# The edge walk's messages on VectorE: two operations of two tiles in place of one operation of four tiles

## The chip, the cores and the metric

The kernel runs on one core of one Trainium2 chip. The metric is the time of one execution in device microseconds; the time given for a kernel is the median over its runs.

## What is computed

The input is a graph of 6250 nodes with 256 features each and 200000 edges (`src`, `dst`, sorted by `dst`). A graph attention layer comes first, then a mixture of experts with its own attention router. The change lies in the attention layer, whose core is, cut to what matters:

```python
q, k, v = x @ Wq + bq, x @ Wk + bk, x @ Wv + bv           # each 6250 x 8 heads x 32
logits = einsum('ehd,ehd->eh', q[dst], k[src]) / sqrt(32)
seg_max = segment_max(logits, dst)
expv = exp(logits - seg_max[dst])
denom = segment_sum(expv, dst)
agg = segment_sum((expv / denom[dst])[:, :, None] * v[src], dst)
out = agg + (x @ Wskip + bskip)
y = x + gelu(out); y = layernorm(y) * gamma + beta
```

After it follow a residual addition, a second attention over 131072 other edges that yields scores for four experts, and the two best experts of each node.

## The kernel before

The kernel is written engine by engine: each engine has its own instruction stream, and semaphores (`ok["..."]`) order them. It has stages that follow each other: `prepare` (normalisation, the four products, a sort of the router's edges on VectorE), `attend` (the edge walk, where the change is), `node_update`, `route_experts` and `route_gates`.

**The walk.** Edges lie in tiles of 128 (one edge per partition) and four tiles make a group (`G = 4`); there are 391 groups. Nodes lie in 49 windows of 128. A turn handles one group against one window; a table worked out on the chip says which (`g_tab`, `w_tab`), so a group that straddles two windows has two turns. There are 439 turns. The loop is unrolled 144 turns deep, so that one line of the code stands for many instructions.

**Gathers.** GpSimd (L740) fetches the key and value rows of each tile's sources from device memory with one indirect DMA per tile (128 rows of 2 KB) into `KV`, a ring of 8 groups. Before it overwrites a group's place it waits for the count `ok["msg"]` to reach the last turn that used the group (L737), so it runs up to 8 groups ahead.

**One turn on VectorE** (`body`, L848), with the turn that each step works for: the maximum over tiles `tile_max` (L801, turn s), `seg_max` (L790, s+1), a running maximum by scan (L797, s+2), the new node maximum `m_new` (L810, s), the messages `msg` (L833, s-1), the rescaling of the running sums in `agg_ps` (L828, s-1), `m_fall` (L815, s), the products `prod` of keys and queries (L841, s+4), their sum to logits `lg` (L845, s+4), and the kept maximum (L819, s). VectorE works through this list in order; a wait holds up all that stands behind it.

**The messages.** `msg` is a ring of two tiles [128, 4, 8, 33]: for each of 4 tiles and 8 heads 32 values and, in the 33rd place, the weight that ScalarE put there (`weights`, L914, an exponential). L833 multiplies the 32 values of `KV` by that weight, broadcast along the 32. Both inputs lie in the on-chip memory SBUF.

**Around it.** TensorE's `sums` (L1008) multiply each tile of messages by its one-hot matrix and add to `agg_ps`; they wait for `msg`, for `scaled` (L828) and for `oh32` (L918). ScalarE's `keep_sums` (L891) then copies `agg_ps` to `acc`, and L828 of the next turn waits for that copy. TensorE's order in a turn is: `turn_logits` (L970, L972), `differences` (L979, L981), `maxima` (L995 to L1000, for which L801 waits), `queries` (L961), `sums` (L1008), `turn` (L951). SyncE issues two loads per turn (L754, L756).

Of the kernel before, what the change touches and what calls it, by code (L numbers as in the profile page):

```python
# [22 lines left out]
ALU = mybir.AluOpType  # L23
# [3 lines left out]
P = 128  # L27
N, D = 6250, 256
# [3 lines left out]
HEADS = 8  # L32
DH = D // HEADS
HW = DH + 1
E = 200000
G = 4
# [9 lines left out]
KVR = 8  # L46
# [47 lines left out]
def bc(ap, shape):  # L94
    return ap.broadcast_to(shape)
# [562 lines left out]
def attend(nc, k):  # L658
# [8 lines left out]
    with ExitStack() as ctx:  # L667
# [17 lines left out]
        msg = [sb(f"msg{i}", [P, G, HEADS, HW], F32) for i in range(2)]  # L685
        KV = sb("KV", [P, KVR * G, 2 * D], F32)
# [10 lines left out]
        ok = {n: nc.alloc_semaphore(f"at_{n}") for n in names}  # L697
# [22 lines left out]
        def ring(s, n):  # L720
            return (s.v if isinstance(s.base, int) else s.offset) % n

        def load(eng, tab, s, hi):
            return eng.value_load(tab[0:1, bass.ds(s.v, 1)], min_val=0, max_val=hi)

        with nc.Block() as block:
# [40 lines left out]
            def _(v):  # L767
                groups, windows = {}, {}

                def group(s):  # L770
                    if s.offset not in groups:
                        groups[s.offset] = load(v, k.g_tab, s, NT - G)
                    return groups[s.offset]
# [10 lines left out]
                def tiles(s):  # L784
                    return bass.ds(group(s) & (KVR * G - G), G)
# [44 lines left out]
                def message(s):  # L830
                    v.wait_ge(ok["p"], s.v + 1)
                    m = msg[ring(s, 2)]
                    v.tensor_tensor(m[:, :, :, 0:DH], KV[:, tiles(s), D:2 * D].rearrange("p t (h d) -> p t h d", d=DH),  # L833
                                    bc(m[:, :, :, DH:HW], [P, G, HEADS, DH]), ALU.mult).then_inc(ok["msg"], 1)

                def product(s):
                    v.wait_ge(ok["tiles"], group(s) + G)
# [10 lines left out]
                def body(s, last):  # L848
                    if there(s):
                        tile_maxima(s)  # L850
                    if there(s + 1):
                        segment_max(s + 1)
                    if there(s + 2):
                        scan(s + 2)
                    if there(s):
                        raise_max(s)
                    if there(s + (-1)):
                        message(s + (-1))
                        scale_sums(s + (-1))
                    if there(s):  # L860
                        fall(s)
                    product(s + 4)
                    if there(s) and not last:
                        window(s + 1)
                    logits(s + 4)
                    if there(s):
                        keep_max(s)
                    if there(s) and not last:
                        group(s + 5)
# [4 lines left out]
                walk(v, body, 4, enter)  # L874
                enter()
                message(LAST)
                scale_sums(LAST)

# [961 lines left out]
```

## Time and profile before

| | us |
|---|---|
| median of three runs | 6026.1 |
| the three runs | 6003.67, 6047.68, 6026.1 |
| the profiled execution, own time | 6072.03 |
| its span, first to last instruction | 6070.2 |

The profile is one execution on the one core, so no core is slower than another; the mean granted TensorE clock is 0.783. A stretch's share of busy time is an average over unlike stages, so the rows further down are taken from the walk where one needs them. "Idle" is the time in which an engine stood still just before an instruction, with what ended it: "remote" and "issue" are ends that the trace does not put down to an instruction it shows.

### The profile page before, as it was taken

To read this page: it belongs to the slowest core of one execution; us is meant where nothing else is said; L and a number is where in the kernel's file an instruction comes from. 1 tells how busy PE (TensorE), PEld (TensorE's weight loads), DVE (VectorE), ACT (ScalarE), POOL (GpSimd) and SP (SyncE) were. 2 spreads that over 40 slices of the span, in tenths; PEclk is the share of its full clock that TensorE was granted. 3 is DMA by queue.
4 is the path that set the end of the run, shared out by engine and by line. 5 is a ranking of instruction groups with operands and counts; after the bars stand their busy time and mean duration, and the time that the engine had idled before them with its cause. 6 is when DMAs were issued, how large, how long until landed. Compare 5 with 4: busy or idle time off the path is not lost. (4 is left out here: it accounts for less than half of the span.)

```text
span 6070.2 us, 106026 instructions
## 1 busy us (share of the span) xinstructions
PE 4019.9 (66%) x26108; PEld 2798.7 (46%) x26109; DVE 3462.9 (57%) x9273; ACT 2551.0 (42%) x6256; POOL 2623.5 (43%) x2719
## 2 busy tenths in 40 slices
PE   7857777777777777777777774346566665565540
PEld 3335555555555555555555553323333333333330
DVE  8946666666666665666666668524444444444347
ACT  4435545544445544544455545323333333333320
POOL 3244444444444444444444441354444444444540
PEclk9978788887787888778888886568777778787765
DMA  6455555555555555555555554211111111110116
GB/s 213 145 159 150 161 156 150 151 156 151 146 158 146 160 152 150 149 154 153 153 156 152 160 158 156 64 12 21 18 21 18 21 18 21 18 21 18 22 18 254
DMA packets 367688, 676.86 MB, mean 112 GB/s; under 512 B 70294, under 2 KB 240482, under 8 KB 367074
## 3 DMA queue, kind: packets, MB, share of 16 engines
q0 software_dynamic: 157888, 420.64, 26.2%
q1 hardware_dynamic: 183106, 223.48, 11.4%
q10 hardware_dynamic: 26080, 25.70, 1.4%
q8 instruction: 245, 4.01, 0.3%
q14 instruction: 369, 3.02, 0.2%
HBM read 582.00 MB, written 87.58 MB: 110 GB/s over the span
## 5 line engine op out<-in xcount | busy, mean ns | idle before, releaser
L740 POOL DMA_INDIRECT KV<-kv_d,src_i x1564 | 1516.3, 970 | 1788.5 <-DVE msg L833 1342.3
L1384 POOL DMA_INDIRECT re_src<-src_tab_d,rsrc x1024 | 974.4, 952 | 1021.8 <-SPq L1394 711.4
L1008 PE MATMUL agg_ps<-msg,oh 128*128 128x264 f32 x3512 | 1148.8, 473 | 337.7 <-issue 326.3
L1008 PEld LDWEIGHTS agg_ps<-msg,oh 128*128 128x128 f32 x3512 | 800.1, 239 | 603.4 <-issue 434.3
L961 PE MATMUL Q<-q,ohT 128*128 128x256 bf16 x5328 | 841.2, 309 | 219.6 <-issue 218.4
L1592 PE MATMUL ex_y_ps<-ex_w,ex_hid 128*112 128x256 f32 x1792 | 562.2, 455 | 213.2 <-issue 211.4
L961 PEld LDWEIGHTS Q<-q,ohT 128*128 128x128 bf16 x5328 | 539.9, 108 | 345.5 <-issue 244.6
L891 ACT COPY acc<-agg_ps 128x264 f32 x439 | 166.4, 379 | 1219.4 <-remote 767.0
L1511 ACT COPY re_ohT<-re_ohT_ps 128x1024 bf16<-128x1024 bf16 x179 | 181.1, 1012 | 1142.4 <-remote 966.3
L903 ACT ACTIVATE square<-iota_b,off 128x128 bf16<-128x128 bf16 x1784 | 569.4, 392 | 0.3
L841 DVE TENSOR_TENSOR prod<-KV,Q 128x1024 f32<-128x1024 f32 x443 | 536.4, 1211 | 48.1 <-remote 43.0
L833 DVE TENSOR_TENSOR msg<-KV,msg 128x1024 f32<-128x1024 f32 x439 | 531.4, 1211 | 55.2 <-ACT msg L914 45.2
L828 DVE TENSOR_TENSOR agg_ps<-agg_ps,fac 128x264 f32<-128x264 f32 x439 | 191.0, 435 | 647.1 <-ACT acc L891 423.8
L845 DVE TENSOR_REDUCE lg<-prod 128x32 f32<-128x1024 f32 x443 | 540.5, 1220 | 15.1
L1592 PEld LDWEIGHTS ex_y_ps<-ex_w,ex_hid 128*112 128x112 f32 x1792 | 362.9, 213 | 334.4 <-issue 262.3
L1580 PE MATMUL ex_h<-acc,ex_w 128*128 (+1 forms) x896 | 453.4, 633 | 13.8 <-issue 9.7
L910 ACT COPY ohT<-ohT_ps 128x512 bf16<-128x512 bf16 x445 | 253.2, 569 | 273.5 <-remote 230.9
L801 DVE TENSOR_REDUCE tile_max<-turned_ps 128x8 f32<-128x32 f32 x439 | 82.8, 189 | 495.4 <-remote 488.7
L1461 DVE TENSOR_TENSOR ex_y<-ex_y_ps,ex_b 112x256 f32<-112x256 f32 x224 | 89.5, 417 | 480.6 <-PE ex_y_ps L1592 248.7
L1571 PE MATMUL re_agg<-re_split,re_oh 128*128 128x60 bf16 x1408 | 83.9, 201 | 413.5 <-issue 300.5
L906 ACT ACTIVATE oh<-square,one 128x512 bf16<-128x512 bf16 x446 | 321.9, 722 | 14.5
L1554 PE MATMUL re_ohT_ps<-ident_b,re_oh 128*128 128x128 bf16 x1432 | 142.6, 250 | 222.5 <-issue 137.2
(262 smaller groups left out, 6266.0 us busy)
## 6 DMA issues: line engine op xcount, KB each, us to landing
q<-q_d SPq DMA_DIRECT2D x446, 192.0 KB
y_d<-ex_y ACTq DMA_DIRECT2D x56, 448.0 KB
rg_ye<-y_d SPq DMA_DIRECT2D x7, 3584.0 KB, 11.8
KV<-kv_d,src_i POOLq DMA_INDIRECT x1564
nu_xs<-xs_d SPq DMA_DIRECT2D x7, 2688.0 KB, 11.9
re_src<-src_tab_d,rsrc POOLq DMA_INDIRECT x1024
kv_d<-pr_kv SPq DMA_DIRECT2D x49, 256.0 KB, 2.2
xs_d<-pr_xs SPq DMA_DIRECT2D x49, 256.0 KB, 2.3
```

Source lines behind the costliest of these rows:

```text
L740: pool.indirect_dma_start(out=KV[:, t % (KVR * G), :], out_offset=None, in_=k.kv_d, in_offset=bass.IndirectOffsetOnAxis(ap=k.src_i[:, t:t ...
L833: v.tensor_tensor(m[:, :, :, 0:DH], KV[:, tiles(s), D:2 * D].rearrange("p t (h d) -> p t h d", d=DH), bc(m[:, :, :, DH:HW], [P, G, HEADS, ...
L841: v.tensor_tensor(prod[:, :, :], KV[:, tiles(s), 0:D], Q[ring(s, 2)][:, :, :], ALU.mult).then_inc(ok["prod"], 1)
L845: v.reduce_sum(lg[s.slot][:, :], prod[:, :, :].rearrange("p t (h d) -> p (t h) d", d=DH), AX.X).then_inc(ok["lg"], 1)
L903: q = act.activation(square[:, t, :], k.iota_b[:, :], ACT.Square, bias=off[s.slot][:, t:t + 1])
L906: act.activation(oh[ring(s, OHR)][:, :, :], square[:, :, :], ACT.Relu, bias=k.one[:, :], scale=-1.0).then_inc(ok["oh"], 1)
L910: act.copy(ohT[ring(s, OHR)][:, :, :], ohT_ps[:, :, :]).then_inc(ok["ohT"], 1)
L961: m = pe.matmul(Q[ring(s, 2)][:, t, :], ohT[ring(s, OHR)][:, t, :], q3[s.slot][:, c * D:(c + 1) * D], start=(c == 0), stop=(c == 2))
L1008: m = pe.matmul(agg_ps[:, 0:HEADS * HW], oh32[ring(s, 2)][:, t, :], msg[ring(s, 2)][:, t, :, :].rearrange("p h e -> p (h e)"), start=False ...
L1384: pool.indirect_dma_start(out=gs[:, t % (RING * RG), :], out_offset=None, in_=k.src_tab_d, in_offset=bass.IndirectOffsetOnAxis(ap=k.rsrc[: ...
L1580: m = pe.matmul(h_ps[f % 2][:, 0:UN], k.w1_sb[:, u.at % NE, c, f * P:(f + 1) * P], k.xT[:, bass.ds(u.block, 1), c, half * UN:(half + 1) * ...
L1592: m = pe.matmul(y_ps[w % 2][0:YN, 0:D], hid[u.at % 2][:, f, w * YN:(w + 1) * YN], k.w2_sb[:, u.at % NE, f, :], start=(f == 0), stop=(f == ...
```

## The change

L833 multiplied all four tiles in one `tensor_tensor`. Now a loop over `a = 0, 2` does tiles `a` and `a + 1`. The second operation alone raises `ok["msg"]`. The wait for `ok["p"]` stays ahead of the first, and there is no wait between the two.

```diff
                 def message(s):
                     v.wait_ge(ok["p"], s.v + 1)
                     m = msg[ring(s, 2)]
-                    v.tensor_tensor(m[:, :, :, 0:DH], KV[:, tiles(s), D:2 * D].rearrange("p t (h d) -> p t h d", d=DH),
-                                    bc(m[:, :, :, DH:HW], [P, G, HEADS, DH]), ALU.mult).then_inc(ok["msg"], 1)
+                    for a in range(0, G, G // 2):
+                        half = v.tensor_tensor(m[:, a:a + G // 2, :, 0:DH],
+                                               KV[:, bass.ds((group(s) & (KVR * G - G)) + a, G // 2), D:2 * D].rearrange("p t (h d) -> p t h d", d=DH),
+                                               bc(m[:, a:a + G // 2, :, DH:HW], [P, G // 2, HEADS, DH]), ALU.mult)
+                    half.then_inc(ok["msg"], 1)
```

The list of VectorE's instructions around the messages of one turn inside the loop, before (REGISTER_ALU, TENSOR_LOAD and ISA are instructions of its sequencer that fetch and work out addresses; a wait stands in brackets):

```order
L810 SCALAR_TENSOR_TENSOR m_new<-tile_max,m_all 128x8
L724 REGISTER_ALU [waits at_p]
L724 TENSOR_LOAD g_tab
L724 ISA x2
L833 REGISTER_ALU
L833 ISA
L833 TENSOR_TENSOR msg<-KV,msg 128x32x32
L828 TENSOR_TENSOR agg_ps<-agg_ps,fac 128x264 [waits at_acc,at_fac]
L815 TENSOR_TENSOR m_fall<-m_new,m_all 128x8 [waits at_m_new]
```

And the same turn in the changed kernel, whose lines below the change stand three further down:

```order
L810 SCALAR_TENSOR_TENSOR m_new<-tile_max,m_all 128x8
L724 REGISTER_ALU [waits at_p]
L724 TENSOR_LOAD g_tab
L724 ISA x2
L834 REGISTER_ALU
L834 ISA
L834 TENSOR_TENSOR msg<-KV,msg 128x16x32
L834 ISA
L834 TENSOR_TENSOR msg<-KV,msg 128x16x32
L828 TENSOR_TENSOR agg_ps<-agg_ps,fac 128x264 [waits at_acc,at_fac]
L815 TENSOR_TENSOR m_fall<-m_new,m_all 128x8 [waits at_m_new]
```

One address instruction and one operation of half the size come in, and the first operation is halved; nothing changes places, on this engine or on another.

## Rows read from the trace of the kernel before

**Rows 1.** The page's busy line: busy time, share of the span, instructions of each engine.

```profile
PE 4019.9 (66%) x26108; PEld 2798.7 (46%) x26109; DVE 3462.9 (57%) x9273; ACT 2551.0 (42%) x6256; POOL 2623.5 (43%) x2719
```

**Rows 2.** The page's costliest groups: count, busy us, mean ns, idle us before.

```profile
L740 POOL DMA_INDIRECT KV<-kv_d,src_i x1564 | 1516.3, 970 | 1788.5 <-DVE msg L833 1342.3
...
L833 DVE TENSOR_TENSOR msg<-KV,msg 128x1024 f32<-128x1024 f32 x439 | 531.4, 1211 | 55.2 <-ACT msg L914 45.2
L828 DVE TENSOR_TENSOR agg_ps<-agg_ps,fac 128x264 f32<-128x264 f32 x439 | 191.0, 435 | 647.1 <-ACT acc L891 423.8
```

**Rows 3.** Line L833 alone: duration ns min/median/max, first and last start.

```profile
L833 DVEq FUSED_REGOPS  x439: 15/64/81, 399.3 to 3683.8; - x147
L833 DVE TENSOR_TENSOR msg<-KV,msg x439: 1204/1206/1282, 399.5 to 3684.0; 128x1024 f32<-128x1024 f32 x147
```

**Rows 4.** Windows, walk and 7 us of it: busy by engine, PEclk, DMA share, GB/s.

```profile
394.00:3688.00 3294.00, 2475.93 (x18004) 1858.39 (x18001) 2064.47 (x4391) 1650.64 (x4826) 1485.64 (x1532) 0.81 0.53 152
...
2035.00:2042.00 7.00, 2.51 (x17) 1.01 (x14) 0.00 (x0) 0.00 (x0) 4.45 (x5) 0.71 0.76 219
```

**Rows 5.** Waits, 400 to 3700 us: who for whom, us, times, longest.

```profile
POOL KV L740 <- DVE msg L833: 1342.3, 228, 21.9
...
DVE tile_max L801 <- remote: 488.7, 166, 6.7
...
DVE agg_ps L828 <- ACT acc L891: 423.8, 163, 8.3
...
DVE agg_ps L828 <- issue: 222.2, 90, 6.9
```

**Rows 6.** Timeline of VectorE, 2023 to 2043 us: start, duration, line.

```profile
2023.09 0.19 DVE L801 TENSOR_REDUCE tile_max<-turned_ps 128x8 f32<-128x32 f32 x1 [2.37 <-remote]
...
2023.70 1.20 DVE L833 TENSOR_TENSOR msg<-KV,msg 128x1024 f32<-128x1024 f32 x1
2024.84 0.42 DVE L828 TENSOR_TENSOR agg_ps<-agg_ps,fac 128x264 f32<-128x264 f32 x1
...
2027.69 0.18 DVE L801 TENSOR_REDUCE tile_max<-turned_ps 128x8 f32<-128x32 f32 x1
...
2033.62 1.21 DVE L833 TENSOR_TENSOR msg<-KV,msg 128x1024 f32<-128x1024 f32 x1
2042.51 0.44 DVE L828 TENSOR_TENSOR agg_ps<-agg_ps,fac 128x264 f32<-128x264 f32 x1 [7.68 <-ACT acc L891]
```

**Rows 7.** Timeline of GpSimd, 2030 to 2048 us.

```profile
2030.27 0.95 POOL L740 DMA_INDIRECT KV<-kv_d,src_i  x1 [8.28 <-DVE msg L833]
...
2032.78 0.95 POOL L740 DMA_INDIRECT KV<-kv_d,src_i  x1 [0.30 <-issue]
2034.03 1.63 POOL L740 DMA_INDIRECT KV<-kv_d,src_i  x1 [0.31 <-issue]
...
2039.72 0.95 POOL L740 DMA_INDIRECT KV<-kv_d,src_i  x1 [0.30 <-issue]
2047.96 0.95 POOL L740 DMA_INDIRECT KV<-kv_d,src_i  x1 [7.29 <-DVE msg L833]
```

**Rows 8.** Timeline of TensorE in the same stretch, one matmul.

```profile
2036.11 0.17 PE L999 MATMUL turned_ps<-last_b,oh 128*128 x1 [0.60 <-issue]
```

**Rows 9.** Timeline of VectorE in the sort of `prepare`, operations on 512 columns.

```profile
90.21 0.69 DVE L304 TENSOR_TENSOR so_key<-so_key 128x512 f32<-128x512 f32 x1
90.82 0.69 DVE L305 TENSOR_TENSOR so_key<-so_key 128x512 f32<-128x512 f32 x1
...
92.15 1.16 DVE L305 TENSOR_TENSOR so_key<-so_key 128x512 f32<-128x512 f32 x1
```

**Rows 10.** Line L305 alone, as rows 3.

```profile
L305 DVE TENSOR_TENSOR so_key<-so_key x136: 677/685/1169, 48.5 to 324.4; 128x512 f32<-128x512 f32 x136
```

**Rows 11.** Line L740 alone, as rows 3.

```profile
L740 POOL DMA_INDIRECT KV<-kv_d,src_i x1564: 943/949/2060, 339.5 to 3638.6; - x196
```

**Rows 12.** Timeline of GpSimd in the sort, around 92 us.

```profile
91.91 0.85 POOL L268 TENSOR_TENSOR pr_resid<-pr_qf,pr_q 128x256 f32<-128x256 f32 x1 [2.88 <-ACT pr_qf L560]
```

## Prediction

> **What bounds the kernel now.** I read the page's busy line first: no engine is busy for more than 66% of the span [rows 1], so the time is made of waits and has to be looked for stage by stage. The chain that ended last is no help: it covers the last stage only and never reaches the walk. So I went to the groups and the waits of the walk. The groups give L828 647 us of idle time ahead of it and GpSimd's gathers 1516 us of work beside 1788 us of idling, with the messages (1211 ns each) named as what they waited for [rows 2]. The 439 messages start at 399.5 us and the last at 3684.0 us [rows 3]: 3284.5 us over 438 intervals, 7.50 us per turn, more than half of the kernel. VectorE is busy for 2064 of the walk's 3294 us, 63% [rows 4]. It has two long waits: ahead of L828, for ScalarE's copy of the sums (163 times, 423.8 us) or with no end shown (90 times, 222.2 us), and ahead of L801, for TensorE's `maxima` (166 times, 488.7 us) [rows 5].
>
> The timeline shows two kinds of turn, short and long. From L801 at 2023.09 to L801 at 2027.69 nothing waits once it has begun: 4.60 us, a turn at VectorE's own pace [rows 6]. In the turn whose messages start at 2033.62 the next operation, L828, comes at 2042.51 after 7.68 us of idling [rows 6]. What happens meanwhile: GpSimd issues eight gathers in a row from 2030.27 to 2039.72, about 1.25 us apart (2032.78 to 2034.03) [rows 7]; in 2035 to 2042 the DMA engines carry 219 GB/s, against 152 over the walk, and TensorE is busy for 2.51 of 7 us [rows 4], with matmuls that come singly after gaps such as 0.60 us "issue" in the middle of a group without a wait [rows 8]. `sums` and so the copy come late. GpSimd is not late itself: it waited for messages 228 times, 1342 us in all [rows 5], and it does so because the ring is full, eight groups ahead. So the long turns belong to stretches where gathers run back to back and TensorE's stream crawls, and the short ones to VectorE. A turn that is 4.60 us long asks for four gathers of 1.25 us, 5.0 us, which is why short turns cannot follow each other for long.
>
> **The change part by part.** *Two operations for one.* The sort holds the nearest row: independent operations of the same kind, 512 columns, float32, both inputs in SBUF. L305 starts 0.61 us after L304 (90.82 less 90.21) [rows 9] and takes 0.685 us at the median [rows 10]; the halves would end 1.295 us after the first began. The one operation takes 1.206 us [rows 3]. So a turn's messages cost 0.089 us more. The bounds: not below nothing, since the two halves have the columns of the one; and 2 x 0.69 - 1.206 = 0.18 us if the halves should not overlap at all. I take 0.089, as the row has shape, type and placing in common; its operands lack only the broadcast and the gaps of 33, which the one operation of before has as well at 1.206 us.
>
> The Trainium skill, "VectorE: DVE Perf Modes", section on the TRN2 errata, says that an operation that reads SBUF pays a fixed cost once, however long it is, that many small tiles pay it each time, and gives (N + 151) / 0.96 ns for a float32 addition of N columns. That is 691 ns at 512, and the trace agrees with 693 or so in its L304 and L305. Taken twice and end to end, less 1.206, it would give 0.176 us per turn by estimate; the starts 0.61 us apart say half of that.
>
> *The address instruction.* One more ISA row stands between the halves; such a one took 64 ns at the median [rows 3]. The sequencer does it while VectorE works on the first half (0.69 us), so it costs nothing; with that cover gone it would be 439 x 0.064 = 28 us.
>
> *The signal.* No wait is added. `ok["msg"]` is raised by the second half alone, so TensorE's `sums` and GpSimd see it 0.089 us later, not earlier: TensorE could start on the first two tiles, and does not. Behind the message on VectorE stand L828 and all the rest of the turn.
>
> *Where the 0.089 us lands.* In 163 + 90 = 253 turns VectorE stood idle ahead of L828, 2.55 us on the mean (646 / 253) [rows 5]: there the longer message fills idle time. 186 turns remain. In 166 turns VectorE stood idle ahead of the next L801; if these were all among the 186, only 20 turns would pass the cost on, and if none were, 186. That is 1.8 to 16.6 us. A second path leads over GpSimd: each of the 228 waits for a message [rows 5] ends 0.089 us later, so a burst of gathers, and the end of TensorE's crawl with it, could shift by as much: at most 228 x 0.089 = 20 us. These two are not added, since a long turn that is set by the burst is not one at VectorE's pace. I take 10 us, the middle of the range from nothing to 20.
>
> *The gathers.* One gain stands against it. The gather that started at 2034.03 fell into the messages of 2033.62 to 2034.83 and took 1.63 us instead of 0.95 [rows 6, 7]. It ended at 2035.66, 0.83 us after the messages. So a gather that begins within the messages waits for their end. All gathers have a mean of 970 ns [rows 2] and a median of 949 [rows 11]: 1564 x 0.021 = 33 us of such waiting at most. With two halves, a gather that begins in the first may get in at the seam, half-way, and be 0.6 us earlier. But GpSimd idles for 1342 us waiting for messages, so of these 33 us little is on any path; I count nothing and keep the 33 us as a bound for the gain.
>
> The Trainium skill, "SBUF — State Buffer", section "Who interferes with whom", has this as a rule: a VectorE instruction with two SBUF inputs contends with a GpSimd instruction that reads SBUF, and the one that comes second blocks until the first is done. The delayed gather agrees with it.
>
> **The sum.** Against the profiled execution's own 6072.0 us: 6072 + 10 = 6082. Against the median, which lies 46 us below that execution: 6026 + 10 = 6036 us, +0.2%. The three runs lie 44 us apart, and I take 1% (60 us) as what a measurement of this kernel can tell from no change; so the forecast is no change.
>
> **The rivals.** *The seam costs more than the row of the sort says (slower).* At the seam the port can pass to GpSimd, and then the second half waits. In the sort the L305 at 92.15 took 1.16 us instead of 0.69 [rows 9] because GpSimd's L268, which reads SBUF too, had begun at 91.91 and lasted 0.85 [rows 12]: 0.47 us. If in half of the turns a gather took the seam at this price, 220 x 0.47 = 103 us, with the 10 us 6139, +1.9%. It decides from 60 / 439 = 0.137 us on per turn that no wait swallows. Against it: 3.6 gathers start per turn already, and the longest of 439 messages is 1282 ns against 1206 at the median [rows 3], so a gather holds a message up by 0.08 us at most. Chance 0.07.
>
> *The seam frees the gathers (no change, a little faster).* If all 33 us went and all lay on the path: 6036 - 33 = 6003 us. For it: the delayed gather stood in the very burst in which TensorE crawled [rows 4, 7, 8]. Against: GpSimd's idle time. Chance 0.10.
>
> *The bursts come apart (faster).* If a turn of VectorE took longer than the four gathers it frees, the gathers of two groups would no longer join up, and the crawl might not start. TensorE lost about 4.5 us in 2035 to 2042 (7 less 2.51) [rows 4]; GpSimd's 228 waits against 391 groups mean some 163 bursts of two groups, so up to 163 x 4.5 = 730 us are in play. The condition is 5.0 us; the turn of 4.60 becomes 4.69. It is not met; a tenth of this would be -73 us, 5963. Chance 0.04.
>
> That the two operations are not issued as two is excluded by the list of instructions.
>
> **How the numbers follow.** No change, as summed: 0.79. Gathers freed: 0.10, also within 1%. Bursts come apart: 0.04, faster by over 1%. Seam dearer: 0.07, slower by over 1%. So 0.04, 0.89, 0.07. The likeliest is 6036. Low end: the freed gathers' 6003 less some of the spread of the runs, 5992. High end: all of 439 turns exposed at 0.089 us would be 39 us, 6065, with some of the same spread 6078; halves without any overlap, again with every turn exposed (439 x 0.18 = 79 us, 6105), are left out, since 253 waits ahead of L828 speak against that.
>
> **What would show it.** In the changed kernel's profile the message's line should hold 878 operations of 0.69 us, the second 0.61 us after the first, and an address instruction that ends before the first half does. The idle time ahead of L828 should fall by some 20 us (253 x 0.089) and not disappear. The turns without a wait should be 4.69 us. Gathers over 1.1 us should become fewer or shorter, and GpSimd's waits for messages stay near 1340 us. The walk should stay within 30 us of 3284. I would be wrong if the second halves took over 0.8 us (the seam), or if the number of eight-gather bursts changed so that the walk moved by over 60 us, in either direction.

## The result, and the profile after

| | before | after |
|---|---|---|
| median, runs side by side on one chip, us | 6045.77 (19 runs) | 6086.12 (19 runs) |
| ratio, 95% interval | | 1.0058 [1.0034, 1.0081] |
| span of the profiled execution, us | 6070.2 | 6111.9 |

The changed kernel is 40 us slower by the medians, four times the forecast's 10 us, and at 6086 us it lies 8 us above the range. Of the 50 us between it and the forecast's 6036 us, 20 are the kernel before itself, whose median over 19 runs lies that far above the median of three that I started from. The ratio is below the 1% that I took for the smallest difference a measurement tells, but with 19 runs on either side its interval excludes no change. Two of the changed kernel's 19 runs, and its profiled execution, lie over 1.5% above its fastest run and so count as slow ones: with the two its mean is 38.7 us above before's, without them 35.0.

The page of the changed kernel, busy line and the groups that answer to [rows 1, 2]:

```profile
PE 3985.6 (65%) x26108; PEld 2793.3 (46%) x26109; DVE 3485.2 (57%) x9712; ACT 2550.0 (42%) x6256; POOL 2623.4 (43%) x2719
...
L740 POOL DMA_INDIRECT KV<-kv_d,src_i x1564 | 1514.2, 968 | 1806.7 <-DVE msg L834 1342.8
...
L834 DVE TENSOR_TENSOR msg<-KV,msg 128x512 f32<-128x512 f32 x878 | 561.4, 676 | 52.9 <-ACT msg L917 43.8
...
L828 DVE TENSOR_TENSOR agg_ps<-agg_ps,fac 128x264 f32<-128x264 f32 x439 | 190.6, 434 | 612.3 <-ACT acc L894 476.3
```

VectorE has 439 operations more and is busy for 22.3 us more over the whole execution; the message's own busy time grew from 531.4 to 561.4 us, 0.068 us per turn. Idle time ahead of L828 fell by 34.8 us.

The message's line, the gathers' line and what L828 waited for (us, times), as in [rows 3, 5, 11]:

```profile
L834 DVEq FUSED_REGOPS  x878: 31/86/474, 402.0 to 3697.7; - x176
L834 DVE TENSOR_TENSOR msg<-KV,msg x878: 671/673/764, 402.2 to 3698.3; 128x512 f32<-128x512 f32 x176
```

```profile
L740 POOL DMA_INDIRECT KV<-kv_d,src_i x1564: 943/949/1839, 342.0 to 3656.8; - x196
```

```profile
  ACT acc L894: 476.3, 170
  issue: 135.3, 64
```

Two halves of 0.673 us; 234 turns with idling ahead of L828 where there were 253. VectorE's timeline shows how the halves stand (start, duration; the view joins the two):

```profile
2057.96 0.18 DVE L801 TENSOR_REDUCE tile_max<-turned_ps 128x8 f32<-128x32 f32 x1
...
2058.54 1.27 DVE L834 TENSOR_TENSOR msg<-KV,msg 128x512 f32<-128x512 f32 x2
2060.64 0.44 DVE L828 TENSOR_TENSOR agg_ps<-agg_ps,fac 128x264 f32<-128x264 f32 x1 [0.82 <-ACT acc L894]
```

The pair takes 1.27 us, so the second starts about 0.60 us after the first (1.27 less 0.67).

**Where the 41.7 us of span went.** Three rows cut the execution into stages: the first and last `tile_max` bound the walk, the first `re_off` and the last `sums` (both VectorE) bound the experts' stage in `route_experts`. Before (first and last start at the end of the times):

```profile
L801 DVE TENSOR_REDUCE tile_max<-turned_ps x439: 178/191/295, 394.0 to 3678.9; 128x8 f32<-128x32 f32 x147
```

```profile
L1413 DVE TENSOR_SCALAR re_off<-rdst,rwbase x179: 223/231/454, 3884.7 to 5929.1; 128x8 f32 x179
```

```profile
L1454 DVE TENSOR_TENSOR sums<-sums,re_agg x176: 216/217/219, 3942.1 to 5935.4; 128x60 f32 x176
```

After, where the lines below the change are numbered three higher:

```profile
L801 DVE TENSOR_REDUCE tile_max<-turned_ps x439: 176/191/276, 396.7 to 3692.7; 128x8 f32<-128x32 f32 x147
```

```profile
L1416 DVE TENSOR_SCALAR re_off<-rdst,rwbase x179: 219/231/480, 3898.0 to 5970.0; 128x8 f32 x179
```

```profile
L1457 DVE TENSOR_TENSOR sums<-sums,re_agg x176: 216/218/219, 3993.0 to 5976.3; 128x60 f32 x176
```

The walk begins 2.7 us later, takes 3296.0 us for 3284.9 (+11.1), and the experts' stage 2078.3 for 2050.7 (**+27.6**); the rest differs by 0.3. In this pair of executions two thirds of the loss lie in a stage that the diff does not touch and that begins 200 us after the last message. (The changed kernel's execution, 6113.7 us, is 28 us above its median, and that of before, 6072.0 us, 26 us above its own, so the sizes are this pair's.)

### The profile page after: what moved, and what is told of

Read it like the earlier page. It is cut to its first block and busy times, and to the rows that moved or that the text cites. A ratio compares the mean times of both kernels' runs of the same rounds, so it can differ in the third digit from the quotient of the medians.

```text
span 6111.9 us, 106904 instructions
## 1 busy us (share of the span) xinstructions
PE 3985.6 (65%) x26108; PEld 2793.3 (46%) x26109; DVE 3485.2 (57%) x9712; ACT 2550.0 (42%) x6256; POOL 2623.4 (43%) x2719
## 5 line engine op out<-in xcount | busy, mean ns | idle before, releaser
L740 POOL DMA_INDIRECT KV<-kv_d,src_i x1564 | 1514.2, 968 | 1806.7 <-DVE msg L834 1342.8
L1011 PE MATMUL agg_ps<-msg,oh 128*128 128x264 f32 x3512 | 1132.8, 466 | 366.9 <-issue 358.1
L834 DVE TENSOR_TENSOR msg<-KV,msg 128x512 f32<-128x512 f32 x878 | 561.4, 676 | 52.9 <-ACT msg L917 43.8
L848 DVE TENSOR_REDUCE lg<-prod 128x32 f32<-128x1024 f32 x443 | 540.5, 1220 | 15.8 <-DVE prod L844 0.7
L828 DVE TENSOR_TENSOR agg_ps<-agg_ps,fac 128x264 f32<-128x264 f32 x439 | 190.6, 434 | 612.3 <-ACT acc L894 476.3
L1583 PE MATMUL ex_h<-acc,ex_w 128*128 (+1 forms) x896 | 437.9, 613 | 22.1 <-issue 17.5
L801 DVE TENSOR_REDUCE tile_max<-turned_ps 128x8 f32<-128x32 f32 x439 | 83.0, 189 | 519.5 <-remote 516.3
L1574 PEld LDWEIGHTS re_agg<-re_split,re_oh 128*128 128x128 bf16 x1408 | 64.3, 105 | 600.7 <-issue 598.8
L1457 DVE TENSOR_TENSOR sums<-sums,re_agg 128x60 f32 x176 | 38.2, 217 | 510.8 <-remote 303.0
```

The costliest lines, as they stand in the source:

```text
L740: pool.indirect_dma_start(out=KV[:, t % (KVR * G), :], out_offset=None, in_=k.kv_d, in_offset=bass.IndirectOffsetOnAxis(ap=k.src_i[:, t:t ...
L834: half = v.tensor_tensor(m[:, a:a + G // 2, :, 0:DH], KV[:, bass.ds((group(s) & (KVR * G - G)) + a, G // 2), D:2 * D].rearrange("p t (h d) ...
L848: v.reduce_sum(lg[s.slot][:, :], prod[:, :, :].rearrange("p t (h d) -> p (t h) d", d=DH), AX.X).then_inc(ok["lg"], 1)
L1011: m = pe.matmul(agg_ps[:, 0:HEADS * HW], oh32[ring(s, 2)][:, t, :], msg[ring(s, 2)][:, t, :, :].rearrange("p h e -> p (h e)"), start=False ...
L1583: m = pe.matmul(h_ps[f % 2][:, 0:UN], k.w1_sb[:, u.at % NE, c, f * P:(f + 1) * P], k.xT[:, bass.ds(u.block, 1), c, half * UN:(half + 1) * ...
```

## The experiments

Two theories. **A, the walk pays:** the second operation's fixed cost, or the later signal to GpSimd, lengthens the walk. **B, the place of the code pays:** each of the 151 places where the code of a message stands has two instructions more, so all of VectorE's later code stands 302 instructions further on (2 x 128 + 46), whatever that does to its fetching. All ratios are against the kernel before, run on the same chip; s.e. is the standard error of the difference of the means, worked out from the runs. The expectations also name a theory C (chance) and a theory D (any added instruction costs), each explained where it comes in.

### The first chip: walk alone, and the change again

Three kernels end after `node_update`; the last two stages are left out, and a copy of `x2_d` is the output. `cut_before` and `cut_after` have the two kernels' walks, `cut_quarters` four operations of one tile each. `after_again` is the changed kernel, unaltered.

```diff
-                route_experts(nc, k)
-            route_gates(nc, k, b_gat, ln_gamma, ln_beta, out)
+                finish(nc, k, out)
```

```diff
-                    v.tensor_tensor(m[:, :, :, 0:DH], KV[:, tiles(s), D:2 * D].rearrange("p t (h d) -> p t h d", d=DH),
...
+                    for a in range(G):
+                        half = v.tensor_tensor(m[:, a:a + 1, :, 0:DH],
...
```

> The kernel before without its last two stages (the router's walk with the experts, and the gates): it ends after the node update and copies x2 to the output, so its output is not the reference's. Every theory expects the time at which the node update ended in the profiles, about 3880 us, and some 10 us for the copy: 3890 us. It is the base for the two cuts beside it.

> The changed kernel with the same two stages left out. Theory A (the longer message is paid in nearly every turn of the walk, 439 x 0.089 us): 39 us over the cut kernel of before. Theory B (the walk pays a quarter of it, as the two profiles show, and the rest of the difference lies in the later stages, whose instructions have moved by 302 places in VectorE's stream): 10 us over it.

> The same cut, the messages in four operations of one tile each. By the rows on 256 columns (start to start 0.336 us, 0.419 us long) a turn's messages take 3 x 0.336 + 0.419 = 1.427 us, 0.221 us more than one operation. Theory A: 439 x 0.221 = 97 us over the cut kernel of before. Theory B: a quarter of that, 25 us.

> The changed kernel once more, whole, for a second profile of it. Theory A: its walk is longer than the 3284 us of before by 30 to 45 us, the 11 us of the first profile being chance, and the experts' stage is back near 2234 us. Theory B: the walk near 3295 us again, the experts' stage near 2261 us again. Time in both cases 35 us over before.

Measured, medians: `cut_before` 3813.03 us, `cut_after` 3794.01, `cut_quarters` 3824.04 (six runs each). The means give `cut_after` -8.6 us (s.e. 11.7), or -18.5 (s.e. 7.2) if its highest run, 3849.0 us, is left out, and `cut_quarters` +11.2 (s.e. 6.6) against `cut_before`. `after_again` is at 1.0053 [1.0021, 1.0085], +30.5 us (s.e. 8.5): the loss holds on a chip on which before takes 5937.06 us, some 2% less than elsewhere. With the later stages cut off, no loss is to be seen, though 10 us more or less would not show either. The traces of this chip agree: the walk of `cut_before` is 3195.2 us and that of `after_again` 3197.7, 2.5 us more. That spoke against A as the whole.

### The second chip: the code moved, without the change

`before_shift46` has the messages of before, and 46 stores of one column each at the head of `node_update`, where VectorE waits 5.2 us for `const` anyway: the later code stands where after has it, modulo 128. `after_shift82` moves the changed kernel's later code by 82 more, 384 in all, 3 x 128. `before_again` is before; `quarters` is the whole kernel with four operations (906 instructions more, 7 x 128 + 10).

```diff
+        spare = sb("nu_spare", [P, 46], F32)
...
+                for i in range(46):
+                    v.memset(spare[:, i:i + 1], 0.0)
```

> The kernel before once more, for a second profile of it on the chip of this batch, and for the spread that the same code has against itself. Every theory: ratio 1.000 within 0.003. Theory B: its experts' stage is 20 to 30 us shorter than in the kernels whose stream is shifted by 46 places. Theory C (the stages scatter by chance and the walk pays): its experts' stage differs from theirs by chance in either direction.

> The kernel before, its messages in one operation, with 46 one-column memsets on VectorE at the start of the node update, where VectorE waits 5.2 us for constants anyway. 302 added instructions are 2 x 128 + 46, so the streams of the later stages stand as in the changed kernel if blocks of 128 instructions matter. Theory B: 20 to 30 us slower than before, all of it in the experts' stage. Theories A and C: no change, within 10 us of before.

> The changed kernel with 82 such memsets in the same place: 302 + 82 = 3 x 128, so the later stages stand as in the kernel before. Theory B: the walk's 10 us stay, the rest goes: 6 to 15 us slower than before. Theories A and C: as the changed kernel, 30 to 40 us slower than before.

> Messages in four operations of one tile, whole kernel, 0.221 us more per turn. Theory A: +97 us over before, in the walk. Theory B: some 15 to 25 us in the walk (the cut of it was 11 us over the cut of before), and in the experts' stage something between 0 and 30 us, since its streams are shifted by 906 = 7 x 128 + 10 places. Theory C: +97 us as theory A.

| | ratio [95%] | mean difference, s.e., us |
|---|---|---|
| `before_again` | 0.9989 [0.9960, 1.0019] | +1.4, 6.6 |
| `before_shift46` | 1.0026 [0.9993, 1.0059] | +16.4, 8.3 |
| `after_shift82` | 1.0028 [1.0000, 1.0055] | +15.8, 7 |
| `quarters` | 1.0033 [1.0002, 1.0064] | +23.6, 7.7 |

The ratio on record and the difference of the means weigh the runs differently and need not agree to a few us. Moving the code alone costs about half of the loss, and halves with the later code at a multiple of 128 cost the other half. Neither is settled by this batch alone. `quarters` shows how little of the longer message reaches the end: each of its operations takes 0.406 us, and if all 439 turns paid the 0.22 us on top of 1.206 it would be 97 us.

### The third chip: other places, and a longer turn

`before_shift128` and `before_shift64` are `before_shift46` with 128 and 64 stores. `shifted` has 302 stores ahead of the walk, right behind VectorE's wait for `cleared`. `memset480` puts a store of 480 columns behind each message (0.458 us, where 0.56 was expected), with 105 stores in `node_update` that fill the shift up to 256.

```diff
+                    v.memset(extra[:, :], 0.0)
```

> The kernel before with 128 one-column memsets at the start of the node update: one whole block, so the streams behind stand as in before. Theory B (a shift of the later streams by 46 places costs some 20 us in the experts' stage): within 8 us of before, what the memsets cost beyond the 5.2 us wait that covers them included. Theory D (anything but the code of before costs some 16 us, and the position has nothing to do with it): +16 us as with 46 memsets.

> The same with 64 memsets, half a block. Theory B: the experts' stage is longer than 2051 us by something like what 46 places cost, 10 to 30 us. Theory D: +16 us as well. A stage that stays at 2051 us would say that the position matters in a way that 46 hits and 64 does not, or not at all.

> The kernel before, messages in one operation, and behind them in each turn a memset of 480 columns that nobody reads: 0.56 us more of VectorE's time per turn (480 columns at 0.96 ns and 0.06 us), without a later signal for the messages. 105 memsets of one column follow the walk, so that the later streams stand as in before (151 + 105 = 256). If every turn pays, +246 us in the walk. If a quarter pays, as in the forecast's sum (10 of 39 us), +63 us. If the walk is set by the gathers and swallows the rest, under 30 us.

> The kernel before with 302 one-column memsets on VectorE ahead of the walk, in the wait of 43 us for the first products: the walk and the later stages stand 302 places further on, as behind the changed walk. Theory B: the experts' stage near 2065 us, 15 to 25 us over before, the walk as before. Theories A and C: no change.

| | ratio [95%] | mean difference, s.e., us |
|---|---|---|
| `before_shift128` | 1.0001 [0.9975, 1.0026] | -0.6, 5.7 |
| `before_shift64` | 0.9975 [0.9949, 1.0002] | -4.5, 7.4 |
| `memset480` | 0.9959 [0.9934, 0.9983] | -22.5, 6 |
| `shifted` | 1.0049 [1.0012, 1.0086] | +21.4, 8 |

A shift by 128 costs nothing although it has more stores than the one by 46: it is the place that counts, not the stores, and theory D is out. `shifted` must be read with care, as its walk begins at 404.1 us, 9 us later than the others' (394 to 397); about 12 us are left for the place. `memset480` is the surprise: 0.458 us more of VectorE's time in every turn, twice what `quarters` adds, and the kernel is faster, a gain that its expectation did not name. A is refuted in the form "VectorE's time per turn is paid by the walk".

### The fourth chip: the place once more, and a later signal

`before_early46` has the 46 stores ahead of the walk (the walk starts at 396.2 us, not late). `after_shift18` brings the changed kernel's later code to 320, 2 x 128 + 64. `ahead480` has the store of 480 columns ahead of the message, so that `ok["msg"]` comes later; `memset960` has 960 columns behind it.

> The kernel before with 46 one-column memsets on VectorE ahead of the walk, inside the 43 us wait for the first products, so that no time is added (46 x 0.066 = 3 us) and the streams stand as behind the changed walk. Theory B (position): +10 to 20 us over before, in the experts' stage. Theory C (chance, or the memsets' own time): within 6 us of before.

> The changed kernel with 18 memsets behind the walk: 302 + 18 = 2 x 128 + 64, the position at which the kernel before stood within 8 us of itself or a little faster. Theory B with a cost of the halves' own: +5 to 17 us over before. Theory A (the walk pays all): +35 us. If the halves cost nothing of their own: -10 to 0 us.

> As the memset of 480 columns behind the messages, but ahead of them: the same 0.56 us of VectorE's time per turn, and the signal for GpSimd and TensorE 0.56 us later. If the later signal is what counts (some 228 waits of GpSimd each end 0.56 us later): up to 228 x 0.56 = 128 us over before. If VectorE's time counts: the same as behind, 20 us under before. If nothing but position counts: within 8 us of before.

> A memset of 960 columns behind the messages, 1.06 us per turn: a turn without a wait is 5.66 us, clearly longer than the four gathers of 5.0 us it frees. If longer turns keep bursts apart, the gain of the 480 columns grows: 40 us or more under before. If the gain was another thing, VectorE's time now shows, between 0 and +60 us over the 480 columns.

| | ratio [95%] | mean difference, s.e., us |
|---|---|---|
| `before_early46` | 1.0018 [0.9999, 1.0037] | +13.5, 4.5 |
| `after_shift18` | 1.0013 [0.9990, 1.0035] | +11.2, 6.1 |
| `ahead480` | 0.9845 [0.9801, 0.9890] | -94, 13 |
| `memset960` | 0.9877 [0.9849, 0.9904] | -73, 6 |

`ahead480`, at 5955.6 us against 6053.14, beats both kernels, by far more than the 20 us that its expectation had as the best case. Its waits (us, times, longest) and its walk:

```profile
POOL KV L741 <- DVE msg L835: 1111.5, 199, 22.6
...
ACT acc L893 <- remote: 483.4, 103, 12.9
```

```profile
L802 DVE TENSOR_REDUCE tile_max<-turned_ps x439: 177/192/254, 394.1 to 3557.6; 128x8 f32<-128x32 f32 x147
```

```profile
L834 DVE MEMSET extra<- x439: 458/458/458, 399.8 to 3562.7; 128x480 f32 x147
```

The walk is 3163.5 us, 121 less than the 3284.9 of before's profiled execution, although every signal to GpSimd comes 0.46 us later. (Outside the first chip, the walks of the kernels with the messages of before and nothing added to a turn last 3247.5 to 3284.9 us in their profiled executions, so 84 us of the gain lie beyond their scatter.) GpSimd waited for messages for 231 us less [rows 5], and ScalarE's copy waited 483.4 us with no end shown, where the rows of before and after are:

```profile
ACT acc L891 <- remote: 767.0, 148, 10.4
```

```profile
ACT acc L894 <- remote: 740.3, 135, 14.8
```

`memset960` has 580.1 us in that row and a walk of 3208.9 us:

```profile
ACT acc L893 <- remote: 580.1, 118, 9.1
```

```profile
L802 DVE TENSOR_REDUCE tile_max<-turned_ps x439: 181/184/231, 395.1 to 3604.0; 128x8 f32<-128x32 f32 x147
```

### What the place does, as far as the traces go

In the experts' stage VectorE runs a loop of 1025 instructions. I took the time from each instruction's start to the next in four passes and kept the least, so that what stays is not a wait for another engine that happens to come late. Where the code of before stands, and with 82 more behind after, the loop's instruction 8 begins at least 1.21 us after its forerunner, and every 128th behind it, 136 to 904, at least 0.42 to 0.70 us, in all seven traces so placed; the same instructions need 0.02 to 0.34 us where the code stands elsewhere. With the code 46 on, it is 90, 218, 346 and so on to 986 (0.37 to 0.69 us), and no longer 8; 64 on, only 72, 328, 840 and 968 stand out (0.34 to 0.47). The gaps lie multiples of 128 apart and move against the code by just the 46 or 64 that it moved (8 - 46 = 90 - 128). Rows of like stores, which wait for nothing, show the same: in `before_shift128` the one gap in 128 stores comes behind the 92nd (0.34 us), in `after_shift82`, whose stores stand 302 = 2 x 128 + 46 further on, behind the 46th (0.32 us). A queue of kind "instruction" moved 369 packets and 3.02 MB before, 8192 bytes each, and its count grows with what VectorE executes: 878 instructions more make 6 packets more in the changed kernel, 2634 more make 19 in `quarters`. That a packet is 128 instructions, and that the stream can stand still where the next one is due, is the reading that fits. VectorE's timeline at the head of a pass, before:

```profile
4510.05 0.23 DVE L1413 TENSOR_SCALAR re_off<-rdst,rwbase 128x8 f32 x1 [3.62 <-issue]
4510.32 0.26 DVE L1417 TENSOR_SCALAR re_oh<-iota_b,re_off 128x128 bf16<-128x128 bf16 x1
4511.65 1.23 DVE L1417 TENSOR_SCALAR re_oh<-iota_b,re_off 128x128 bf16<-128x128 bf16 x7 [1.06 <-issue]
```

and with the code 46 on (`before_shift46`):

```profile
4514.48 0.23 DVE L1416 TENSOR_SCALAR re_off<-rdst,rwbase 128x8 f32 x1 [3.58 <-issue]
4514.75 1.44 DVE L1420 TENSOR_SCALAR re_oh<-iota_b,re_off 128x128 bf16<-128x128 bf16 x8
```

Eight like operations, none of which waits for the one before it: before, a gap of 1.06 us after the first; 46 on, none there.

The Trainium skill, "Runtime: NRT & Kernel Launch", section "Instruction fetch mechanics", says that code comes in blocks of 16 KiB, 256 instructions, and that crossing into the next is mostly hidden. Here VectorE's gaps lie 128 instructions apart, and up to 1.06 us of one is not hidden; the measurement decides.

Where the loss shows: TensorE's weight loads of `re_agg` in this stage, which use `re_split` from VectorE, idled with no end shown (us, times, longest) for

```profile
PEld re_agg L1571 <- issue: 483.3, 200, 19.9
```

before, and with the code 46 on

```profile
PEld re_agg L1574 <- issue: 547.0, 202, 22.0
```

The same two numbers for all kernels that hold this stage (the stage from rows like those above; `after_again`, at 46, has 2029.3 and 429 and is left out, as the first chip is quicker and has no trace of before in this stage to set it against):

| place of the later code | kernels | stage, us | this wait, us |
|---|---|---|---|
| 0 | before, `before_again`, `before_shift128`, `after_shift82` | 2050.7, 2050.1, 2046.9, 2039.6 | 483, 473, 461, 481 |
| 0, longer turns | `memset480`, `memset960`, `ahead480` | 2055.8, 2031.7, 2047.7 | 484, 475, 498 |
| 10 | `quarters` | 2047.1 | 471 |
| 46 | after, `before_shift46`, `before_early46`, `shifted` | 2078.3, 2057.8, 2081.3, 2063.8 | 599, 547, 592, 580 |
| 64 | `before_shift64`, `after_shift18` | 2055.1, 2060.8 | 550, 577 |

The stage is 24 us longer at 46 than at 0 on the mean (2070.3 against 2046.8 in the first row), whether the messages are halved or not, and neither the stage (2031.7 to 2055.8 at 0, 2057.8 to 2081.3 at 46) nor the wait (461 to 498 at 0, 547 to 599 at 46) overlaps. These are single executions, and the two longest stages come from executions 24 and 28 us above their kernels' medians; the 14 us by which moving the code alone lengthens the whole kernel (below) are the better size. That the place costs time is shown, and the traces put it in this stage. How it does so isn't. At 64 the wait is as long as at 46, while the stage grows by 11 us and the whole kernel's time, at -4.5 (s.e. 7.4), does not show it. Nor is it the sum of the gaps: beyond the least times of the same instructions elsewhere they add up to 3.5 us per pass at 0, 2.6 at 46 and 1.4 at 64, most where the stage is shortest. Which instruction is held up may count more than for how long; that is not tested.

## Why the prediction was wrong, step by step

**The step that failed is the sum**, "6072 + 10": it took the walk for the whole effect and carried no term for the stages behind it. The working noted one more operation and one more address instruction per turn and asked only what they do in the turn; that 151 copies of them move all the later code by 302 places was not asked. Moved by 46 (modulo 128) and otherwise untouched, the kernel of before pays +16.4, +13.5 and, less the late start, about +12 us, some 14 us together (s.e. 3.5). The range has the same fault, since its high end counted what the turns could pay and nothing else, but it missed for its base as well: set on before's median of 19 runs, 20 us higher, it would have ended at 6098 us and held the 6086.

**The 10 us for the halves had the right size; that the walk pays them is not shown.** Halves with the later code at a place where moving it alone showed no cost (0 and 64) are +15.8 and +11.2 us, 13 together (s.e. 4.6). In the profiled pair the walk grew by 11.1 us, but walks scatter by more: 3247.5 to 3284.9 us where the messages are whole, 3253.9, 3288.6 and 3296.0 where they are halved (`after_shift82`, `after_shift18`, after), and 2.5 us more for halves on the first chip. Place and halves add up to 27 us, against 38.7 and 30.5 us by the means in the two comparisons of the change (some 35 together, s.e. 5). The 8 us between are within the errors, and are not explained.

**Two operations for one.** 0.673 us each, the second 0.60 after the first; forecast 0.69 and 0.61. Per turn the message's busy time grew by 0.068 us, where 0.089 was forecast, and the shortest turn went from 4.58 to 4.64 us instead of 4.60 to 4.69.

**The address instruction** is longer than the row that priced it (86 ns at the median of all 878 against 64), and no cost of it shows: the 1.27 us of the pair are no more than two overlapping halves.

**Absorbed ahead of L828.** Forecast to fall by some 20 us and not disappear; it fell by 34.8 to 612.3 us. In exchange the idling ahead of L801 grew by 28 us (516.3 after, by the waits, against 488.7 in [rows 5]):

```profile
DVE tile_max L801 <- remote: 516.3, 163, 5.8
```

**The signal over GpSimd.** GpSimd's waits stayed at 1342.8 us as forecast, but the path itself, "at most 228 x 0.089 = 20 us", is not there: `ahead480` delays every one of these signals by 0.458 us and is 94 us faster. That the walk's 10 us came out right is no proof of how they were divided.

**The gathers.** Forecast fewer or shorter over 1.1 us. They are 63 against 58, where other traces of whole messages have 59 to 78; the longest fell from 2060 to 1839 ns, but the mean is 968 ns against 970. Neither fewer nor shorter is to be seen, and the rival in which the seam frees them did not happen. The seam was not dear either: the longest half is 764 ns, under the 0.8 us named.

**The bursts.** Runs of eight gathers went from 133 to 118 if gaps of up to 0.5 us are allowed within a run, or to 130 with gaps of up to 1 us (133 before either way), and the walk did not change by over 60 us, as expected. The condition that the rival named, a turn of 5.0 us or more, deserves more than the 0.04: the three kernels that meet it, `ahead480` and `memset480` with shortest turns of 5.0 us and `memset960` with 5.6 in all but one, are the three that gained. Halves, at 4.64, stay below. It did not go as that rival said, though: `ahead480` still has 128 runs of eight and `memset960` 145, and in `ahead480` TensorE's steps of 0.65 to 0.78 us, the crawl's, are nearly as many as before (251 against 264). What it loses is the copy's wait, and why is open; whether the longer code of the walk itself has a part was not tested.

## What to carry to other kernels

An edit in a loop that is unrolled many times moves all the code behind it on that engine: count the instructions added, look at what stages follow, and compare their lengths before and after, since a loss there isn't in the edit. A control that adds the same number of idle instructions, and one that adds a multiple of 128, tells place from work at the price of two runs. And in a stage set by bursts, an engine's time per turn has no price of its own: kernels with 0.07 us more per turn lost some 13 us here, those with 0.46 and 0.86 us more gained 22 to 94.

## What the runs showed of the hardware beside this

TensorE's stream crawls in stretches in which gathers run back to back: in the burst of [rows 7, 8] its matmuls start at 2035.35, 2036.11, 2036.85 and 2037.59 us, about 0.74 us apart, and SyncE's address instructions there take 0.72 us each. VectorE and ScalarE are not held like that: of the 264 steps of 0.65 to 0.78 us in TensorE's stream over the walk, VectorE began three or more instructions in 27 and ScalarE in 18. Two chips differ by 1.8% with one and the same kernel: 5937.06 us on the first, 6043.75 to 6053.48 on the others. The walk of the changed kernel there is 3197.7 us against 3296.0 (first and last `tile_max` of `after_again`), 98 of the 149 us between the two profiled executions, so most of the difference lies in the gathers' stage:

```profile
L801 DVE TENSOR_REDUCE tile_max<-turned_ps x439: 175/186/279, 394.6 to 3592.3; 128x8 f32<-128x32 f32 x147
```
